# Normalising m on ScalarE, and the late FFN low parts on VectorE, in an adaptive-norm block

### What does this kernel compute?

```python
h = _layernorm(x, axis=-1) * (1 + ca) + sa
x = x + ga * attn(h)      # q, v, gate projections; decay scan of v along the
                          # tokens; layernorm(q*state)*gamma+beta; *silu(gate); @ Wo.T
h = _layernorm(x, axis=-1) * (1 + cb) + sb      # called m in the kernel
# FFN: 1024 hidden units
hid = jnp.square(jax.nn.relu(h @ W_fc.T))
y = hid @ W_proj.T        # called drive
# five steps of a leaky unit driven by y; the number of its spikes / 5
x = x + gb * spike_count(y) / 5
```

### Which lines change?

- ScalarE normalises m by token, as `x1 * factor + shift`, with factor and shift for each token; GpSimd makes the shift (minus mean times factor). VectorE did it before. It stands between chunks 4 and 5 of the FFN on ScalarE, followed by the copy of m's lower halves.
- The gate's Silu goes from before chunk 6 to behind chunk 7.
- `sq_lo` of chunks 6 and 7 is made by VectorE, around the centring of the next x, and not by GpSimd.
- Before the loop: GpSimd makes the low part of the projection weights ahead of an inverse deviation; the FFN's gain rows are made by VectorE in slot 0, in three steps and not by GpSimd in five.
- In slot 0 TensorE makes chunk 3 ahead of the attention output.
- In the last slot VectorE takes Relu and Square in one step from PSUM for chunks 3 to 7, and TensorE's sums of chunks 5 to 7 wait for these.

```diff
 # GpSimd
+            def shift_of_m(t):
+                wait(pool, moments_ready["m"], t + 1)
+                nc.gpsimd.tensor_scalar(shift_m[:, :], moments["m"][:, 0, :], -1.0, None, ALU.mult)\
+                    .then_inc(mean_negated, 1)
+                inverse_std("m", t)
+                pool.wait_ge(mean_negated, t + 1)
+                pool.wait_ge(rstd_ready["m"], t + 1)
+                nc.gpsimd.tensor_tensor(shift_m[:, :], shift_m[:, :], moments["m"][:, 1, :], ALU.mult)\
+                    .then_inc(shift_m_ready, 1)
...
                 if live(s, B):
-                    inverse_std("m", s + B)
-                if live(s, B) and not goes_back("m", s):
+                    shift_of_m(s + B)
+                if live(s, B) and goes_back("m", s):
+                    pool.wait_ge(m_tok_ready, s + B + 1)
+                elif live(s, B):
                     upper_m(s)
                 if live(s, 0):
-                    for k in range(3, 6):
+                    for k in range(3, EARLY):
                         low(s, k)
                 if live(s, A):
                     inverse_std("y", s + A)
-                if live(s, 0) and not ends(s):
-                    for k in range(6, F):
-                        low(s, k)
...
-            inverse_std("m", 0)
+            shift_of_m(0)
             inverse_std("y", 1)
+            weight_low(3, raw_proj, proj_hi[:, :, :], proj_lo[:, :, :])
             inverse_std("x", 3)
-            weight_low(3, raw_proj, proj_hi[:, :, :], proj_lo[:, :, :])
-            then(hold_from_zero(1))
-            gain_b = gain_rows[:, 1, :]
-            nc.gpsimd.tensor_scalar(gain_b, gain_b, 1.0 / STEPS, None, ALU.mult).then_inc(mod_ready, 1)
 # ScalarE
+            def normalise_m(s, p):
+                t = s + B
+                act.wait_ge(shift_m_ready, t + 1)
+                act.wait_ge(x1_ready, t + 1)
+                wait(act, m_halves_ready, 2 * (t - FIRST["m"]))
+                act.wait_ge(wo_lo_ready, t // PER_BATCH + 1)
+                for c in range(C):
+                    last = nc.scalar.activation(m_tok[:, c, :], x1[:, (p + B) % RING, c, :], ACT.Identity,
+                                                scale=moments["m"][:, 1, c:c + 1], bias=shift_m[:, c:c + 1])
+                last.then_inc(m_tok_ready, 1)
...
                 if live(s, 0):
-                    for k in range(3, 6):
-                        hidden(s, k)
+                    hidden(s, 3)
+                    hidden(s, 4)
+                if live(s, B):
+                    normalise_m(s, p)
                 if live(s, B) and not goes_back("m", s):
                     m_to_halves(s)
+                if live(s, 0):
+                    for k in range(5, F):
+                        hidden(s, k)
                 if live(s, A):
                     gating(s)
-                if live(s, 0):
-                    for k in range(6, F):
-                        hidden(s, k)
 # VectorE (its normalise_m is gone)
+            def chunk_low(s, k):
+                dve.wait_ge(sq_hi_ready, s * F + k + 1)
+                nc.vector.tensor_tensor(sq_lo[:, k, :], sq[:, k % SQ, :], sq_hi[:, k, :].bitcast(F32),
+                                        ALU.subtract).then_inc(late_lo_ready, 1)
...
+                if starts(s):
+                    ffn_gain_rows()
...
-                if live(s, B):
-                    normalise_m(s, p)
                 if live(s, E):
                     scale_count(s)
                 if ends(s):
                     last_hidden(s)
+                    chunk_low(s, F - 1)
                 if live(s, A):
                     stats_of("y", s, p)
                     stats_settled("y", s)
                     moments_of("y")
+                if live(s, 0) and not ends(s):
+                    chunk_low(s, F - 2)
                 if live(s, X):
                     centre("x", s, p, 0)
                     centre("x", s, p, 1)
+                if live(s, 0) and not ends(s):
+                    chunk_low(s, F - 1)
+                if live(s, X):
                     scale("x", s, 0)
                     scale("x", s, 1)
...
             def last_hidden(s):
                 for k in range(3, F):
-                    n = s * F + k
-                    dve.wait_ge(relu_ready, n + 1)
-                    dve.wait_ge(sq_lo_ready, n + 1 - SQ)
-                    nc.vector.tensor_tensor(sq[:, k % SQ, :], relu[:, k % RELU, :], relu[:, k % RELU, :],
-                                            ALU.mult).then_inc(sq_ready, 1)
...
+                    dve.wait_ge(relu_ready, s * F + k + 1)
+                    n = s * F + k - SQ
+                    low_done(dve, n // F, n % F)
+                    nc.vector.scalar_tensor_tensor(sq[:, k % SQ, :], half(fc_ps, k % 2), 0.0, relu[:, k % RELU, :],
+                                                   ALU.max, ALU.mult).then_inc(last_sq_ready, 1)
 # TensorE
-                wait(pe, relu_ready, n - 1)
+                if ends(s) and k >= 5:
+                    pe.wait_ge(last_sq_ready, k - 4)
+                else:
+                    wait(pe, relu_ready, n - 1)
...
+                if starts(s):
+                    hidden(s, q, 3)
                 if live(s, B):
...
                 if live(s, A) and goes_back("y", s):
+                    pe.wait_ge(gate_ready, s + A + 1)
                     turn_back("y", s + A)
```

More of the change, by code:

```diff
@@ L145, in adaln_block @@
         settled = sb("settled", [P, 1])
+        shift_m = sb("shift_m", [P, C])
         y_tok = by_token[:, 0, :, :]
@@ L194, in adaln_block @@
             sem, ("m_tok_ready", "m_halves_ready", "m_halves_out", "m_in"))
-        scale_b_ready = sem("scale_b_ready")
+        scale_b_ready, mean_negated, shift_m_ready = map(sem, ("scale_b_ready", "mean_negated", "shift_m_ready"))
         gains_out, ga_in, gb_in = map(sem, ("gains_out", "ga_in", "gb_in"))
@@ L200, in adaln_block @@
             sem, ("fc_summed", "relu_ready", "sq_ready", "sq_hi_ready", "sq_lo_ready"))
-        last_lo_ready = sem("last_lo_ready")
+        late_lo_ready, last_sq_ready = map(sem, ("late_lo_ready", "last_sq_ready"))
         planes_ready, planes_out, y_tok_in = map(sem, ("planes_ready", "planes_out", "y_tok_in"))
@@ L272, in y_tokens, with low_done @@
             return pair[1] if isinstance(s, int) and s == -2 else drive if before(s) else pair[0]
+        EARLY = 6
+        def low_done(engine, s, k):
+            if s == NT - 1 and k == EARLY:
+                engine.wait_ge(sq_lo_ready, EARLY * s + k + 1)
+            elif k >= EARLY:
+                engine.wait_ge(late_lo_ready, 2 * s + (1 if s == NT - 1 else k - EARLY + 1))
+            else:
+                engine.wait_ge(sq_lo_ready, EARLY * s + k + 1)
         def last_block(c):
@@ L543, in slot @@
                     inverse_std("y", s + A)
-                if live(s, 0) and not ends(s):
-                    for k in range(6, F):
-                        low(s, k)
                 if ends(s):
-                    low(s, 6)
+                    low(s, EARLY)
                 if live(s, E) and s < NT:
@@ L646, in hidden_square @@
                 wait(act, relu_ready, n + 1)
-                wait(act, sq_lo_ready, n + 1 - SQ)
+                if n >= SQ:
+                    low_done(act, (n - SQ) // F, (n - SQ) % F)
                 nc.scalar.activation(sq[:, k % SQ, :], relu[:, k % RELU, :], ACT.Square).then_inc(sq_ready, 1)
             def hidden_high(s, k):
-                wait(act, sq_ready, s * F + k + 1)
+                if ends(s) and k >= 3:
+                    act.wait_ge(last_sq_ready, k - 2)
+                else:
+                    wait(act, sq_ready, s * F + k + 1)
                 nc.scalar.activation(sq_hi[:, k, :], sq[:, k % SQ, :], ACT.Copy).then_inc(sq_hi_ready, 1)
@@ L732, in slot @@
                     hidden_relu(s, 3)
-                    hidden_relu(s, 4)
-                    hidden_high(s, 3)
-                    for k in range(5, F):
+                    for k in range(4, F):
                         hidden_relu(s, k)
@@ L800, in _ @@
             h_high(-1)
+            normalise_m(-1, 3)
             act.wait_ge(scale_b_ready, 1)
@@ L900, in normalise_by_token @@
                 last.then_inc(by_token_normed, 1)
[L902 to L912, removed]
             def spike_pass(s, k):
@@ L994, in last_hidden, with ffn_gain_rows @@
                 for k in range(3, F):
-                    n = s * F + k
-                    dve.wait_ge(relu_ready, n + 1)
-                    dve.wait_ge(sq_lo_ready, n + 1 - SQ)
-                    nc.vector.tensor_tensor(sq[:, k % SQ, :], relu[:, k % RELU, :], relu[:, k % RELU, :],
-                                            ALU.mult).then_inc(sq_ready, 1)
[L1000 to L1003, removed]
+                    dve.wait_ge(relu_ready, s * F + k + 1)
[7 more added lines that the diff above has]
+                                        ALU.subtract).then_inc(late_lo_ready, 1)
```

(11 more changed lines are left out.)

### What does the profiler show before the change?

The page is one execution under the profiler, slowest core; times in us unless marked ns, Lnnn a source line. Parts: engine busy times, 40 slices in busy tenths (PEclk is TensorE's granted clock), DMA queues, the critical chain, the costliest instruction groups (busy, mean ns, idle before and its releaser), DMA issues.

```text
span 629.1 us, 9184 instructions
## 1 busy us (share of the span) xinstructions
PE 585.9 (93%) x3409; PEld 510.6 (81%) x3409; DVE 509.1 (81%) x836; ACT 412.1 (66%) x585; POOL 374.3 (59%) x297
## 2 busy tenths in 40 slices
PE   8987859999999999999999999989998999999796
PEld 7775758888888878888888878888887888897785
DVE  4688267888997889988998899988899888948387
ACT  3354664867678595867678585857869486667360
POOL 2551982665848565665848575664947555465356
PEclk7999969999999999999999999989999999999899
DMA  8422165355645566355555575444655535030102
GB/s 349 158 71 101 34 170 168 101 116 187 167 169 135 168 167 196 107 133 170 168 168 134 168 152 187 131 122 147 161 176 134 168 114 156 0 102 2 43 0 68
DMA packets 104653, 84.37 MB, mean 134 GB/s; under 512 B 66192, under 2 KB 91808, under 8 KB 104352
## 3 DMA queue, kind: packets, MB, share of 16 engines
q1 hardware_dynamic: 104320, 82.98, 45.1%
q10 hardware_dynamic: 288, 0.79, 0.3%
HBM read 46.94 MB, written 22.67 MB: 111 GB/s over the span
## 4 chain that ended last, share of the span: by engine, by line
PE 47%; POOL 22%; DVE 16%; DMA 6%; issue 4%; ACT 3%; SPq 1%; DVEq 0%; POOLq 0%
PE drive L1215 16%; POOL sq_lo L484 12%; PE pair L1171 11%; PE fc_ps L1171 10%; PE pair L1215 7%; DVE m_tok L909 3%; POOL moments_y L478 3%; DVE stats_m L853 2%; DVE x L950 2%; POOL moments_m L478 2%; POOL by_token L497 2%; DMA rows_y<-stat_rows_y 1%; DVE spikes L922 1%; DMA m_planes<-by_token 1%; POOL var_eps_y L475 1%
## 5 line engine op out<-in xcount | busy, mean ns | idle before, releaser
L484 POOL TENSOR_TENSOR sq_lo<-hidden_f,sq_hi 128x512 fp32r<-128x512 f32 x127 | 172.9, 1377 | 121.9 <-ACT sq_hi L652 121.9
L1215 PE MATMUL drive<-proj_hi,sq_hi 128*128 128x256 f32 x480 | 142.5, 297 | 25.9 <-POOL sq_lo L484 21.6
L1215 PE MATMUL drive<-proj_lo,sq_hi 128*128 128x256 f32 x480 | 138.9, 289 | 0.0
L1215 PE MATMUL drive<-proj_hi,sq_lo 128*128 128x256 f32 x480 | 138.6, 289 | 0.0
L1215 PEld LDWEIGHTS drive<-proj_hi,sq_hi 128*128 128x128 f32 x480 | 94.6, 197 | 32.6 <-POOL sq_lo L484 27.3
L642 ACT ACTIVATE hidden_f<-fc_ps 128x512 f32<-128x512 f32 x128 | 75.0, 586 | 65.2 <-PE fc_ps L1171 65.2
L1171 PE MATMUL fc_ps<-m_hi,fc_hi 128*128 128x512 f32 x256 | 101.4, 396 | 1.4 <-ACT hidden_f L642 1.2
L1171 PE MATMUL fc_ps<-m_hi,fc_lo 128*128 128x512 f32 x256 | 101.2, 395 | 0.0
L1215 PEld LDWEIGHTS drive<-proj_lo,sq_hi 128*128 128x128 f32 x480 | 94.7, 197 | 0.5
L1215 PEld LDWEIGHTS drive<-proj_hi,sq_lo 128*128 128x128 f32 x480 | 94.7, 197 | 0.0
L652 ACT ACTIVATE sq_hi<-hidden_f 128x512 fp32r<-128x512 f32 x128 | 80.7, 631 | 5.8 <-DVE hidden_f L998 2.3
(11 more groups left out here) (144 smaller groups left out, 1184.7 us busy)
## 6 DMA issues: line engine op xcount, KB each, us to landing
xt<-x_tok SPq DMA_DIRECT2D x16, 512.0 KB, 5.3
xr<-x_tok SPq DMA_DIRECT2D x16, 512.0 KB, 7.1
out_tok<-x SPq DMA_DIRECT2D x15, 512.0 KB, 2.9
h<-x_ch SPq DMA_DIRECT2D x14, 512.0 KB, 6.2
rows_x<-stat_rows_x SPq DMA_DIRECT2D x14, 512.0 KB, 4.4
m_planes<-by_token SPq DMA_DIRECT2D x14, 512.0 KB, 3.3
y_planes<-by_token SPq DMA_DIRECT2D x13, 512.0 KB, 2.8
rows_y<-stat_rows_y SPq DMA_DIRECT2D x13, 512.0 KB, 3.9
```

The source lines that it names most:

```text
L484: nc.gpsimd.tensor_tensor(sq_lo[:, k, :], sq[:, k % SQ, :], sq_hi[:, k, :].bitcast(F32), ALU.subtract).then_inc(sq_lo_ready, 1)
L1215: last = nc.tensor.matmul(out[:, c * D:(c + 1) * D], x[:, c * P:(c + 1) * P], w, start=start and i == 0, stop=stop and i == len(weights) - 1)
```

### How fast was the old version?

| | before |
|---|---|
| median time | 627.15 us |
| the profiled execution: time, span | 630.92 us, 629.1 us |
| TensorE (PE) busy | 585.9 us, 93% |
| VectorE (DVE) busy | 509.1 us, 81% |
| ScalarE (ACT) busy | 412.1 us, 66% |
| GpSimd (POOL) busy | 374.3 us, 59% |
| subtractions `sq_lo` on GpSimd | 127, mean 1377 ns |

### What was expected?

The prediction took TensorE to bound the kernel and summed 12 + 4 + 1 + 3 - 1 = 19 us of gains; as new waits tend to take part of such gains, it said 610 us, range 602 to 619.

### Did it help?

New time over old: 1.0181, so slower.

| | before | after |
|---|---|---|
| median time | 627.84 us (4 runs) | 639.39 us (638.52 to 640.37, 4 runs) |
| ratio to before | | 1.0181, 95% interval 1.0147 to 1.0215 |
| span of the profiled execution | 629.1 us | 638.6 us |
| VectorE busy | 509.1 us | 494.9 us |
| ScalarE busy | 412.1 us | 445.4 us |

The kernel got slower by 1.8%, though VectorE and GpSimd have less to do.

What follows compares the result with a forecast made beforehand.

Steps and rivals of the forecast that it cites:

- TensorE sets the pace, so a slot is its 33.8 us of work plus its waits: Steady slot: 35.33 us between last block products, 33.8 us TensorE matrix work, the missing 1.5 us waiting for low parts.
- 1.5 us of waiting a slot becomes 0.6, and 13 slots give 12 us: Steady slots: TensorE's low-part wait of 1.5 us becomes about 0.6, including a new Relu-related wait of 0.2 to 0.5; 12 us saved.
- The sum: Whole kernel: steady slots 12, slot 0 4, start 1, slot 14 3, last slot minus 1; 19 us gained.
- the way to the other side: Steady slots: late chunk 5 Relu and chunk 7 low part, VectorE and GpSimd slowing each other; 633 us; slower, chance 0.04.
- Start and slot 0 give 5 us: Before the loop and slot 0: 4 us back from TensorE's 6.7 us low-part wait, 1 us from a shorter start.
- Slot 14 gives 3 us, the last slot takes 1: Slot 14: 3 of TensorE's 4.2 us scaled-count wait go; last slot: chunk 5's product waits for VectorE's square, costing about 1.

### Why was the prediction wrong?

I forecast 610 us; it took 639.4, against 627.8 before.

The main cause: in the changed kernel VectorE and not TensorE sets the slot. VectorE's list now stops in the middle for ScalarE's chunk 6, whose low part it has to make, and GpSimd's addition of the spike count holds it right behind. Normalised on ScalarE, m is ready 1.0 us later than on VectorE (counted from the start of the new x), and with it both lists that begin there are late, ScalarE's (chunks 5 to 7) and GpSimd's (a copy, three low parts, the addition); chunk 6 reaches VectorE 2.8 us later. With m back on VectorE, the copy of its lower halves back behind chunk 5 and all else of the change kept, the kernel took 621.4 us, 18 us less than the changed one. With m left on ScalarE and the low parts of chunks 6 and 7 back on GpSimd it took 627.0 us, 12 us less.

A steady slot is counted below between VectorE's first passes over the finished `drive` in one slot and the next; it took 35.86 us before and 37.61 after as a mean of 12.

- *TensorE sets the pace, so a slot is its 33.8 us of work plus its waits.* This is the step that failed. It holds for the kernel before, not after. In the changed kernel TensorE has 12% of the chain that ended last and VectorE 47%, and four of the five shorter slots with TensorE's clock at 0.95 were as long (37.27 to 37.30 us) as the one at 1.00 (37.29), while before such slots took 35.22 and 35.67 us at 0.95 and 34.2 at 1.00. I asked when each low part would be there for TensorE, and not what VectorE's wait for chunk 6 would hold up behind it: the centring and scaling of x, the modulations on ScalarE, and by those VectorE's whole next slot. VectorE was busy 14 us less than before and yet set the pace, since in 11 slots it stood 30.6 us for chunk 6. With m back on VectorE, too, TensorE had only 8% of the chain: there VectorE was busy 34.2 us of a slot of 36.3.
- *1.5 us of waiting a slot becomes 0.6, and 13 slots give 12 us.* The old wait (13.7 us between 130 and 550 us, so 1.2 a slot on average) went altogether. The new one, for chunk 5's Relu, was 1.9 us and not 0.2 to 0.5. I had the Relu done 8.6 us behind the attention output product; it took 10.0 (364.34 to 374.32). Of the 1.4 us, 0.4 is m on ScalarE (2.09 us, estimated 1.7) and the rest VectorE, which began the new x 1.2 us after that product's end (365.54), where it had been 0.14 us before. The twelve steady slots lost 21.1 us in all.
- *The sum has no term for one engine holding another*; only the way to the other side names it. VectorE's scaling of x took 3.49 us beside GpSimd's addition and 1.31 us when the addition was cut to 16 columns; that run took 618.2 us. Such holds are not new: before, the centring of x took 1198 ns a half beside GpSimd's low parts, where 683 is its time alone. But centring and scaling of x do not stand in the chain of the kernel before from one block product to the next (306.74 to 342.07 us), and now they do. That the hold was free before was not tested by a run. The Trainium skill, "SBUF — State Buffer", section "Who interferes with whom", says that a VectorE instruction with two SBUF inputs contends with a GpSimd instruction that reads SBUF. By that rule, the traces agree: the addition held whichever SBUF-only subtraction, centring or scaling it met, and two spike passes, with one input in PSUM, took 2.47 us beside a GpSimd copy of 2.06 us, which is their usual 1.22 each.
- *Start and slot 0 give 5 us.* They gave 10.4 us: the mechanism was right and the size too small. All of the 6.7 us wait for low parts went, where I had 4, and with it a 2.4 us wait of the attention output for VectorE that I had not counted.
- *Slot 14 gives 3 us, the last slot takes 1.* From the 14th of VectorE's first passes to the 15th it took 30.14 us in place of 32.47, so 2.3 us came back, and behind that 29.0 in place of 29.3: the last slot took nothing. But the slot ahead of these ran at the longer pace (37.06 us for 35.56), so the three together gained 1.1 us only; with m on VectorE they took 90.6 us in place of 96.2.
- *The way to the other side* named the right ingredients, a late chunk 5 and two engines in each other's way, but priced them at 633 us, for it too took TensorE's waits as all there is to a slot. At 4 chances in 100 it was held far too unlikely.

The two parts nearly add up. In the 2nd to the 7th steady slot, where before's trace is undisturbed (clock 1.00), a slot took 35.33 us before, 36.29 with the low parts on VectorE alone, 36.51 with m on ScalarE alone and 37.66 with both: 0.96 and 1.18 us for each, 2.33 together. The 0.2 us left over are too few to say that one part makes the other worse. What is shown is that, with both in place, both lists bind at once. Cutting 0.85 us off ScalarE's list (its copy of m's lower halves short) left the steady slot at 37.56 us, cutting 1.2 us off GpSimd's (its low part of chunk 4 short) left it at 37.60, and both together gave 36.79. Left open is what the gate's Silu behind chunk 7 is worth in the kernel before; ahead of chunk 6 it made the changed kernel's slot 0.93 us longer.

### What carries over to other kernels?

An engine that is off the path needs its own ledger: before giving it a step that waits for another engine in the middle of its list, add up its work, its waits and the time in which a neighbour holds it, round the loop to the same step a slot later, and compare that with the pace of the engine that leads. When two lists start at the same event and both must pass before a third engine is free, shortening either shows nothing, so an experiment that gives nothing does not clear its suspect; shorten both. Moving work from a busier to an idler engine can lose if the result then comes later on the chain that everything waits for.

### What did the runs show of the hardware?

- VectorE's f32 operations on SBUF stand nearly still beside GpSimd's addition of 1024 columns. A pair of 512-column operations took 3.46 to 3.50 us across an addition of 2.6 to 2.8 us, and 1.29 us without it, whether it was the low parts, the centring or the scaling, and ended 0.5 to 1.2 us behind it. I had not expected the hold to be of the same length wherever it fell. GpSimd's subtractions of 512 columns hold it too: beside three of them the centring took 2.38 and 2.79 us in two kernels.
- GpSimd's small operations of 128x4 leave VectorE free: the centring took 1.29 us between 378.10 and 379.39 across a power of 1.33 us, and in another kernel a low part that began 0.24 us into a power still took 0.69. GpSimd is the one that is held: its 128x4 addition took 0.69 us beside a low part of VectorE and 0.20 alone.
- ScalarE's Identity of 256 columns with a factor and a shift for each row takes 0.59 us, and 0.81 us for 512; halving the columns takes off little over a quarter.
